# An adjacency kernel: logarithms, a beginning on two queues, signed squares, and the last quad in halves

### Which function is being tuned?

```python
def layer0(x, adj, W, b):                 # x 4096 x 256, adj 4096 x 4096 of zeros and ones
    A = (adj != 0)
    return A @ (x @ W + b) / A.sum(0)[:, None]

def layer1(X, A, W):                      # hyperbolic, curvature -1, artanh and norms clamped
    mx = X @ W
    XW = tanh(norm(mx) / norm(X) * artanh(norm(X))) * mx / norm(mx)
    gamma = maximum(2 / (1 - sum(XW * XW)), 1e-15)
    two_mean = (A @ (gamma * XW)) / clamp_abs(A @ (gamma - 1))
    a_mean = two_mean / (1 + sqrt(maximum(1 - sum(two_mean ** 2), EPS)))
    AXW = tanh(A.sum(-1) * artanh(norm(a_mean))) * a_mean / norm(a_mean)
    u = relu(artanh(norm(AXW)) * AXW / norm(AXW))
    return tanh(norm(u)) * u / norm(u)

x = layernorm(x + layer0(x, adj, W0, b0))
x = layernorm(x + layer1(x, adj, W1))
```

### Which lines change?

Beginning: the first tile of the transposed input is a transfer of its own, weights and bias are issued from ScalarE's queue, ScalarE runs one small copy first, and TensorE runs six identity matmuls. Middle: the first logarithm stands behind a copy and a conversion, the second behind two copies; the last quad's copies out of PSUM stand ahead of a conversion; the first lengths of the products are asked for before the ratio. Second pass: ScalarE no longer squares; VectorE sums the squares of the positive and of the negative entries apart, so that the sum over the rectified rows is picked by the sign of the coefficient, and one power serves all three roots. The last four tiles are finished and stored in halves. Declarations and some lines are left out below.

```diff
+        def parts_of(g):
+            first, end = SECOND[g]
+            if g < len(SECOND) - 1:
+                return [slice(first, end)]
+            return [slice(t, t + 2) for t in range(first, end, 2)]
...
-            sp.dma_start(w0_sb[:, :, :], w0.rearrange("(k p) n -> p k n", p=P)).then_inc(w0_landed, 16)
-            load_xT(0)
-            sp.dma_start(bias_sb[:, :], bias.rearrange("(a n) -> a n", a=1).broadcast_to((P, F)))\
-                .then_inc(bias_landed, 16)
+            sp.dma_start(xT[:, 0, :, 0:P], x_cols[0, :, :, 0:P]).then_inc(first_landed, 16)
+            sp.dma_start(xT[:, 0, :, P:W], x_cols[0, :, :, P:W]).then_inc(xT_landed[0], 16)
             load_xT(1)
             load_chunk(0)
...
+            for t in range(T - C, T, 2):
+                sp.wait_ge(rows_out, t + 2)
+                sp.dma_start(out_rows[Q - 1, :, (t % C) * F:(t % C + 2) * F],
+                             nodes[:, t:t + 2, :].rearrange("p c f -> p (c f)")).then_inc(out_stored, 16)
+            sp.wait_ge(out_stored, 16 * (Q + 1))
...
-                power(pair_roots[:, :, at], pair[:, :, at], halves[:, :, at])
-                power(one["u_norm"][:, at], one["u_square"][:, at], halves[:, 0, at])
-                power(one["rstd"][:, at], one["variance"][:, at], exponents[:, 0, at])
+                power(triple_roots[:, :, at], triple[:, :, at], halves[:, :, at])
+                for part in parts_of(g):
+                    power(one["rstd"][:, part], one["variance"][:, part], exponents[:, 0, part])
...
-            def middle(q, between):
+            def middle(q, between, then=None):
                 if q > 0:
                     store_mx(2 * q - 1)
                 store_x1T(2 * q)
                 convert(between)
+                if then is not None:
+                    then()
                 store_x1T(2 * q + 1)
                 store_mx(2 * q)
...
                     act.activation(sums[:, t, :], acc[:, c, 0:G], ACT.Copy).then_inc(sums_stored, 1)
-                    act.wait_ge(squares_stored, t)
-                    act.activation(junk[:, :], acc[:, c, 0:F], ACT.Square,
-                                   accum_out=one["nom_ss"][:, t:t + 1]).then_inc(squares_stored, 1)
-
-            def squares(first, end):
-                for t in range(first, end):
-                    act.wait_ge(square_arg, t + 1)
-                    act.wait_ge(u_ss_done, t)
-                    act.activation(junk[:, :], sums[:, t, 0:F], ACT.Square,
-                                   accum_out=one["u_ss"][:, t:t + 1]).then_inc(u_ss_done, 1)
-
+
+            act.dma_start(w0_sb[:, :, :], w0.rearrange("(k p) n -> p k n", p=P)).then_inc(w0_landed, 16)
+            act.dma_start(bias_sb[:, :], bias.rearrange("(a n) -> a n", a=1).broadcast_to((P, F)))\
+                .then_inc(bias_landed, 16)
             act.wait_ge(const_ready, 3)
+            warm(ACT.Copy)
...
-            function(slice(*LENGTHS[0]), ACT.Ln, ACT.Tanh)
-            middle(4, CHUNKS - 2)
+            middle(4, CHUNKS - 2, lambda: function(slice(*LENGTHS[0]), ACT.Ln, ACT.Tanh))
...
             store_mx(2 * 7 - 1)
+            store_high(Q - 1)
             convert(CHUNKS + 1)
-            store_high(Q - 1)
             convert(CHUNKS + 2)
             convert(CHUNKS + 3)
             function(slice(*WEIGHTS[3]), ACT.Tanh, ACT.Ln)
             convert(CHUNKS + 4)
-            function(slice(*LENGTHS[1]), ACT.Ln, ACT.Tanh)
             store_x1T(14)
             store_x1T(15)
+            function(slice(*LENGTHS[1]), ACT.Ln, ACT.Tanh)
             store_mx(14)
...
                         if q == 5:
-                            squares(first, end)
-                        if q == 7:
                             function(slice(first, end), ACT.Tanh, ACT.Ln)
             first, end = SECOND[-1]
             function(slice(first, end), ACT.Ln, ACT.Tanh)
-            squares(first, end)
             function(slice(first, end), ACT.Tanh, None)
...
+                if t == 0:
+                    pe.wait_ge(first_landed, 16)
+                elif t == 1 or c == 0:
                     pe.wait_ge(xT_landed[q], 16)
...
-                            pe.wait_ge(squares_stored, C * (b - 1) + i + 1)
+                            pe.wait_ge(sums_stored, C * (b - 1) + i + 1)
...
+            pe.wait_ge(const_ready, 2)
+            for _ in range(6):
+                pe.matmul(banks[:, BANKS - 1, 0:P], ident[:, :], ident[:, :], start=True, stop=True)
             pe.wait_ge(w0_landed, 16)
...
             logarithm = x1_lengths(0)
+            m0 = mx_lengths(0)
             x1_ratio(0, logarithm)
-            m0 = mx_lengths(0)
             m1 = mx_lengths(1)
...
+            def squares(first, end):
+                for t in range(first, end):
+                    dve.wait_ge(sums_stored, t + 1)
+                    h = t % 2
+                    dve.scalar_tensor_tensor(out=x1T[0][:, h * F:(h + 1) * F], in0=sums[:, t, 0:F], scalar=0.0,
+                                             in1=sums[:, t, 0:F], op0=ALU.max, op1=ALU.mult,
+                                             accum_out=one["pos_ss"][:, t:t + 1])
+                    last = dve.scalar_tensor_tensor(out=x1T[1][:, h * F:(h + 1) * F], in0=sums[:, t, 0:F],
+                                                    scalar=0.0, in1=sums[:, t, 0:F], op0=ALU.min, op1=ALU.mult,
+                                                    accum_out=one["neg_ss"][:, t:t + 1])
+                    if h == 1:
+                        link(last)
...
+                alpha = sums[:, at, F + 1]
+                squares(first, end)
+                link(dve.tensor_tensor(c("den"), sums[:, at, F], sums[:, at, F + 2], ALU.add))
...
+                dve.tensor_tensor(c("nom_ss"), c("pos_ss"), c("neg_ss"), ALU.add)
                 link(dve.reciprocal(c("inv_den"), c("v1")))
+                dve.tensor_tensor(c("v3"), c("inv_den"), alpha, ALU.mult)
                 link(dve.tensor_tensor(c("v2"), c("inv_den"), c("inv_den"), ALU.mult))
+                dve.tensor_scalar(below[:, at], c("v3"), 0.0, None, ALU.is_ge)
                 link(dve.scalar_tensor_tensor(out=c("v2"), in0=c("v2"), scalar=-1.0, in1=c("nom_ss"),
                                               op0=ALU.mult, op1=ALU.mult))
-                link(dve.tensor_scalar(pair[:, 0, at], c("v2"), 1.0, EPS, ALU.add, ALU.max))
+                link(dve.copy_predicated(c("neg_ss"), below[:, at], c("pos_ss")))
+                dve.tensor_scalar(triple[:, 1, at], c("nom_ss"), 1e-38, None, ALU.max)
+                dve.tensor_scalar(triple[:, 2, at], c("neg_ss"), 1e-38, None, ALU.max)
+                link(dve.tensor_scalar(triple[:, 0, at], c("v2"), 1.0, EPS, ALU.add, ALU.max))
                 dve.wait_ge(pow_done, ask_power())
...
                 link(dve.tensor_tensor(c("coef"), c("coef"), c("v2"), ALU.mult))
-                for t in range(first, end):
-                    dve.tensor_scalar(sums[:, t, 0:F], sums[:, t, 0:F], one["coef"][:, t:t + 1], 0.0,
-                                      ALU.mult, ALU.max).then_inc(square_arg, 1)
+
+            def rectified(part):
+                for t in range(part.start, part.stop):
+                    last = dve.tensor_scalar(sums[:, t, 0:F], sums[:, t, 0:F], one["coef"][:, t:t + 1], 0.0,
+                                             ALU.mult, ALU.max)
+                link(last)
...
-                dve.wait_ge(u_ss_done, end)
-                link(dve.tensor_scalar(c("u_square"), c("u_ss"), EPS * EPS, None, ALU.max))
-                dve.wait_ge(pow_done, ask_power())
-                link(dve.tensor_copy(c("arg"), c("u_norm")))
+                link(dve.tensor_tensor(c("v2"), c("coef"), triple_roots[:, 2, at], ALU.mult))
+                link(dve.scalar_tensor_tensor(out=c("v2"), in0=c("v2"), scalar=-1.0, in1=c("v2"),
+                                              op0=ALU.mult, op1=ALU.max))
+                link(dve.tensor_scalar(c("arg"), c("v2"), EPS, None, ALU.max))
                 tanh = ask_function()
-                link(dve.reciprocal(c("v2"), c("u_norm")))
+                rectified(parts_of(g)[0])
+                link(dve.reciprocal(c("v2"), c("arg")))
                 dve.wait_ge(act_done, tanh)
-                link(dve.tensor_tensor(c("coef"), c("fun"), c("v2"), ALU.mult))
-                statistics(range(first, end), residual1)
-                link(dve.tensor_scalar(c("variance"), moments[:, at, 1], LN_EPS, None, ALU.add))
-                return ask_power()
+                link(dve.tensor_tensor(c("factor"), c("fun"), c("v2"), ALU.mult))
+                asked = []
+                for part in parts_of(g):
+                    if asked:
+                        rectified(part)
+                    statistics(range(part.start, part.stop), residual1)
+                    link(dve.tensor_scalar(one["variance"][:, part], moments[:, part, 1], LN_EPS, None, ALU.add))
+                    asked.append(ask_power())
```

(54 more changed lines are left out.)

### What did one profiled run look like?

The page is one execution under the profiler, slowest core; times in us unless marked ns, Lnnn a source line. Parts: engine busy times, 40 slices in busy tenths (PEclk is TensorE's granted clock), DMA queues, the critical chain, the costliest instruction groups (busy, mean ns, idle before and its releaser), DMA issues.

```text
span 588.2 us, 9215 instructions
## 1 busy us (share of the span) xinstructions
PE 550.2 (94%) x3392; PEld 493.6 (84%) x3392; DVE 340.6 (58%) x1246; ACT 355.7 (60%) x494; POOL 100.3 (17%) x104
## 2 busy tenths in 40 slices
PE   6999999999999999999999899999999999999930
PEld 5778888888888888778789799999999999999930
DVE  2799985857695959799679430055105420446444
ACT  1655555555555555667774785678557864786731
POOL 2570000000000000133496220012001110112011
PEclk9999999999999999999999899999999999999985
DMA  7969895959794949400025279877876887778710
GB/s 292 419 249 411 317 405 230 416 226 415 294 411 178 404 167 388 184 1 1 2 71 215 99 267 333 270 250 294 287 277 224 313 290 268 267 259 314 282 41 36
DMA packets 22556, 148.04 MB, mean 252 GB/s; under 512 B 2416, under 2 KB 3056, under 8 KB 6128
## 3 DMA queue, kind: packets, MB, share of 16 engines
q1 hardware_dynamic: 22512, 147.47, 66.4%
HBM read 143.26 MB, written 4.19 MB: 251 GB/s over the span
## 4 chain that ended last, share of the span: by engine, by line
PE 77%; DVE 10%; POOL 4%; DMA 4%; issue 3%; ACT 1%; SPq 0%; POOLq 0%; DVEq 0%; ACTq 0%
PE banks L408 35%; PE banks L432 20%; PE banks L434 19%; DMA raw<-in_adj_cols_dram 4%; POOL feats L214 2%; DVE nodes L552 2%; DVE stats L545 2%; DVE nodes L568 1%; PE banks L392 1%; POOL mx_norm L200 1%; PE banks L458 1%; DVE marks L523 1%; DVE moments L548 0%; DVE feats L648 0%; ACT junk L320 0%
## 5 line engine op out<-in xcount | busy, mean ns | idle before, releaser
L432 PE MATMUL banks<-feats,ring 128*128 128x260 f32 x1024 | 245.7, 284 | 0.9 <-DVE nodes L532 0.9
L408 PE MATMUL banks<-feats,ring 128*128 128x512 f32 x1024 | 245.8, 398 | 0.1
L434 PE MATMUL banks<-feats,ring 128*128 128x256 f32 x1024 | 244.8, 281 | 0.0
L408 PEld LDWEIGHTS banks<-feats,ring 128*128 128x128 f32 x1024 | 191.4, 188 | 43.4 <-issue 0.4
L432 PEld LDWEIGHTS banks<-feats,ring 128*128 128x128 f32 x1024 | 193.3, 189 | 1.4 <-issue 1.3
L434 PEld LDWEIGHTS banks<-feats,ring 128*128 128x128 f32 x1024 | 193.4, 189 | 0.1
L270 ACT ACTIVATE ring<-marks 128x2048 fp32r<-128x2048 uint8 x64 | 122.6, 1916 | 90.3 <-PE banks L408 85.9
L523 DVE TENSOR_SCALAR_CACHE_REDUCE marks<-raw 128x512 uint8<-128x512 f32 x256 | 158.7, 683 | 20.2 <-DMA raw<-in_adj_cols_dram 19.9
L270 ACT ACTIVATE ring<-raw 128x2048 fp32r<-128x2048 f32 x64 | 121.6, 1914 | 51.9 <-PE banks L434 50.8
L709 DVE COPY alpha<-wide 128x8 f32<-128x8 f32 (+1 forms) x5 | 0.8, 170 | 97.1 <-ACT junk L313 97.1
L200 POOL TENSOR_TENSOR roots<-spread,exponents 128x8 f32<-128x8 f32 x8 | 13.1, 1643 | 226.4 <-DVEq L502 226.4
(11 more groups left out here) (104 smaller groups left out, 355.6 us busy)
## 6 DMA issues: line engine op xcount, KB each, us to landing
raw<-in_adj_cols_dram SPq DMA_DIRECT2D x128, 1024.0 KB, 5.5
wide<-in_x_cols_dram SPq DMA_DIRECT2D x8, 512.0 KB, 14.2
wide<-in_x_dram SPq DMA_DIRECT2D x4, 1024.0 KB, 7.4
out_dram<-nodes SPq DMA_DIRECT2D x8, 512.0 KB, 7.8
w_sb<-in_w_dram SPq DMA_DIRECT2D x2, 256.0 KB, 4.7
bias_sb<-in_bias_dram SPq DMA_DIRECT2D x1, 128.0 KB, 7.0
```

The source lines that it names most:

```text
L408: last = pe.matmul(acc[:, i, :], ring[:, n % RING, c, i * P:(i + 1) * P], feats[:, C * q + c, 0:2 * F], start=(q == 0 and c == 0), stop=(q ...
L432: pe.matmul(acc[:, i, 0:G], columns, feats[:, t, F:FW], start=(t == 0), stop=False)
L434: last = pe.matmul(acc[:, i, 0:F], columns, feats[:, t, 0:F], start=False, stop=(t == T - 1))
```

### How long did it take before?

| | before |
|---|---|
| median of three runs | 588.35 us |
| the profiled execution's own time | 591.34 us |
| its span in the trace | 588.2 us |
| TensorE busy | 550.2 us (94%) |
| VectorE busy | 340.6 us (58%) |
| ScalarE busy | 355.7 us (60%) |
| GpSimd busy | 100.3 us (17%) |
| first pass of TensorE over the chunks begins | 38.14 us |
| its first seven eighths end | 245.98 us |
| TensorE's last matmul ends | 564.32 us |

### Faster or slower?

Change in run time: -1.1%.

The kernel after takes 582.5 us, the median of four runs (582.35 to 582.81), the kernel before 588.53 us beside it (587.45 to 588.85): a ratio of 0.9891, with a 95% interval of 0.9873 to 0.991. The forecast was 581.3 us. In a later comparison the same pair measured 581.88 and 589.77 us, a ratio of 0.9873 (0.9843 to 0.9902).

What follows compares the result with a forecast made beforehand. Three stretches outside TensorE's two saturated passes were taken to set the time: beginning 1.5, middle 3 and end 2.5 us, summed to 7 us saved, so 581.3 us, range 578.0 to 585.0.

Steps and rivals of the forecast that it cites:

- the middle: Ahead of the second pass: row copies put ahead of the logarithms shorten TensorE's 4.3 us of waits; about 3 us back.
- the beginning: Adjacency transfers: weights and bias on a second queue close the early lull; 1.5 us off.
- clock term: Dense matmuls behind TensorE's 2.8 us wait: eight take 3.27 us, the next eight 1.73; about 1.5 us of granted clock.
- The way to a slower kernel: First logarithm behind a conversion delays ratios some 2.6 us, GpSimd's features start later, TensorE waits; about 590 us, slower 0.04.
- The end: Behind the second pass: shorter step from coef to the residual's factor, plus halves, less squares and larger power; net about 2.5 us.
- Squares on VectorE and the larger power: At the end: last tile's squares cost about 0.3 us net on VectorE; the 12-element power's wait grows by about 0.6.
- the operations that the forecast named: Between coef and the residual's factor: three short VectorE operations, the tanh, two rectifications; about 2.3 us for 4.7, 2.4 less.
- the halves: Last tiles at the end: the last power and store are smaller, saving about 0.9 us more.

### Why was the prediction right, and where its terms were off?

**The main cause.** TensorE no longer waits, ahead of the second pass, for copies of rows out of PSUM that stood on ScalarE behind two logarithms and their table loads. With the whole order of the middle put back (both logarithms, one conversion, the first lengths) and all else of the change kept, the kernel took 586.97 us (0.9952 of the kernel before, where the whole change has 0.9891 and, measured again, 0.9873), and the stretch from the end of the first seven eighths of the first pass to the last matmul grew by 3.0 us in an execution whose granted clock stayed and by 4.6 us in two in which it fell. Of the 7.3 us between the two profiles 4.5 lie there, 2.2 behind the last matmul and 0.5 ahead. The forecast had 3, 2.5 and 1.5. That its sum of 7 us is so close is in part luck: the middle was 1.5 us too small and the beginning 1.0 us too large.

**The middle was forecast at 3 us: right in its mechanism, too small by 1.5.** The forecast took the waits of 4.3 us and 1.5 us of lost clock and held back about half, since VectorE's and GpSimd's chain would move forward by only 1 us. GpSimd's first features did start at 289.11 us in place of 290.90, and 1.3 of these 1.8 us are the middle's own, so that part was sized about right. What was held back was not lost: a wait of 1.0 us was left, and the clock stayed. With the second logarithm alone put back, the row copy came 1.9 us later, the eight dense matmuls took 3.28 us in place of 1.99, and the kernel took 584.93 us; so 1.9 us from the second logarithm and 1.4 from the clock are measured, and 1.1 to 1.3 us are left of the 4.5 for the first logarithm and the orders moved with it. The forecast read its clock term from the eight dense matmuls behind the wait (3.27 us) against the next eight (1.73 us); without a fall the eight behind a wait take 1.99 us, so 1.3 us lie there and the rest in the matmuls that follow. The Trainium skill, "TensorE: Matmul & The Clock Gate", section "What's actually happening", tells of two states of that clock, 1.2 and 2.4 GHz; the traces agree in so far as the granted clock in the kernel before was 1.00 through the wait, 0.50, the lower of the two, from 330 to 332 us, and 1.00 again from 333 us.

**What stood ahead of the copies.** In the kernel before, the second logarithm itself took 0.21 us, the table load behind it 1.28 us and the one-element activation that calls for the table 0.20 us. The Trainium skill, "ScalarE: Activation LUTs", section "What ACT_TABLE_LOAD costs", gives 1283 ns for the load, which agrees, and 1380 ns more for a drain, which this trace does not show: the load begins 0.02 us after the logarithm ends.

**The way to a slower kernel did not come about.** The fear was that the first logarithm, now behind a conversion, would hold back the ratios and with them GpSimd's features. It does run 2.0 us later (283.52 us in place of 281.52), and yet the features start 1.8 us earlier: the lengths are asked for before the ratio, and the copies of the products are no longer held up. In the trace GpSimd takes up the first lengths at 283.01 us in place of 284.34; which of the two orders brings how much was not separated.

**The end was forecast at 2.5 us and gave 2.2; two of its terms were off and nearly cancelled.** With the end put back alone the stretch behind the last matmul was 24.2 us, as before the change, in place of 21.95. Squares on VectorE and the larger power cost 0.9 us up to the roots, as forecast (5.16 us from the last matmul to the first use of the roots, now 6.06). From coef to the factor of the residual 4.86 us became 1.77, which is 3.1 us less where 2.4 were forecast: of the operations that the forecast named, the tanh (0.21 us from 570.55 us) runs beside the rectification of two tiles (0.62 us from 570.61 us) and adds nothing. From the factor to the end 9.48 us became 9.43, where the halves were to save 0.9: the second half's rectification of 0.62 us and its own statistics stand in that stretch, and eat what the smaller power and store save.

**The beginning was forecast at 1.5 us and gave 0.5 in the pair of profiles, and nothing that can be told from one execution to the next.** The failed step is that closing the early lull of the transfers would bring the fourth chunk forward as much. That chunk landed at 27.62 us before, at 26.88 us after, and at 26.27 us with the old beginning in the otherwise new kernel, which took 583.08 us (581.94 to 585.52). In the kernel after it was asked for 1.7 us earlier (13.35 us for 15.04), close to the 1.5 us of the forecast, but took 13.53 us in place of 12.58. Behind the lull the transfers run at some 420 GB/s in either kernel, and nothing in the change lessens the bytes. The Trainium skill, "DMA: Bandwidth & Descriptors", section "Issuing engines are not separate DMA queues", says that transfers issued by different engines run on the same 16 DMA engines and that issuing on several saves only the time to initiate them; the trace agrees in so far as the rate stayed at some 420 GB/s with the weights and the bias on ScalarE's queue.

**Why the time landed at 582.5 and not at 581.3.** The kernel before was timed at 588.53 us and its profile, in which the clock fell, spans 588.2; the kernel after was timed at 582.5 us with a span of 580.9. The spans differ by 7.3 us, close to the 7 us of the forecast; the timed medians differ by 6.0 us in this comparison and by 7.9 in the later one, so the forecast's 7 us lies between the two. The profiled execution of the kernel before took 591.34 us of its own time, more than any of the four timed ones (587.45 to 588.85), and no record shows whether the clock fell in those; the 17 executions of the later comparison have a median span of 588.0 us, as that of the profile.

### What carries over to other kernels?

Where an engine works in program order, put the short copy that feeds the bottleneck ahead of a function that waits for others and drags a table load behind it, and check that the function has slack. Price a wait of TensorE together with what the granted clock does behind it, and look at more than one execution, since the clock does not fall each time. Where an early stage is filled with transfers, as here at some 420 GB/s, do not count on a second queue and an earlier start of the consumers: here they moved waits about and brought less than one execution differs from the next.

### What did the hardware show that was not expected?

- The clock did not follow the length of the wait alone: with waits of 2.81 and 2.82 us in two executions of one kernel, the eight matmuls behind took 1.99 us in one and 2.58 us in the other, and 3.68 us after 3.00 us in a third. The whole stretch to the last matmul took 316.5 us without the fall, and 318.0 and 318.1 with it.
- In one execution, of the kernel with the middle put back and matmuls in its waits, the granted clock was recorded at 0.95 over nearly the whole span. The 896 matmuls of the first pass took no longer for it (207.59 us, against 207.83 us at 1.00 in the second trace of the kernel after), but eight fp32 dense matmuls took 1.95 us in place of 1.89 in the other trace of the same kernel, and nearly all other groups of eight took as much longer; what holds the first pass's matmuls is not shown. At 0.95, then at 1.00:

```profile
330.78 1.95 PE L459 MATMUL banks<-w_sb 128*128 128x256 f32 x8
```

```profile
331.07 1.89 PE L459 MATMUL banks<-w_sb 128*128 128x256 f32 x8
```

- GpSimd's power took 0.70 us for two elements a partition, 1.01 for four, 1.65 for eight and 2.28 for twelve: three roots in one call cost less than a call for two and one for the third.
